# z tiles of the input projection interleaved with the thirds of the x projection, and the first softplus' raw values ahead of the column rows, in a selective-scan vision model

### Which function is being tuned?

```python
def vss_block(x, p):
    xn = layer_norm(x, n1g, n1b)
    xv, z = jnp.split(xn @ in_w, 2, axis=-1)          # input projection, both halves
    z = jax.nn.silu(z)
    xc = conv_general_dilated(xv (channels first), conv_w, 3x3, depthwise)
    xc = jax.nn.silu(xc + conv_b)
    xs = [x0, x1 (columns first), x0 reversed, x1 reversed]
    x_dbl = jnp.einsum('bkdl,kcd->bkcl', xs, xproj_w)  # x projection: dts, Bs, Cs
    delta = jax.nn.softplus(jnp.einsum('bkrl,kdr->bkdl', dts, dt_w) + dt_b)
    ys = ssm_scan(xs, delta, -exp(A_logs), Bs, Cs) + Ds * xs
    y = layer_norm(sum of the four directions) * z
    x = x + y @ out_w
    h2 = gelu(layer_norm(x, n2g, n2b) @ w1 + b1)
    return x + (h2 @ w2 + b2)
```

### What was edited?

TensorE issues the xv tiles first, as before. Then, for each xc tile t, it issues the z tile t of the input projection, waits for xc tile t, and issues that third of the x projection. Of the last third only the two matmuls by rows (q = 0) stand there. Then come the three matmuls of the first softplus' raw values, and after them the two matmuls by columns (q = 1) of the last third. ScalarE takes the z tiles in the same interleaving: two z halves, then the silu of one xc tile. The x projection sums now stand in PSUM banks 0, 1, 2 and 7, apart from the ring (3 to 6). No arithmetic is added or left out.

```diff
--- before.py
+++ after.py
@@ -132,6 +132,7 @@
         V0 = 4
         MEAN = [0, 1]
         VAR = [2, 7]
+        XD = [0, 1, 2, 7]
 
         def delta(kh):
             return work[:, 3 * (kh % 2):3 * (kh % 2) + 3, 0:HALF]
@@ -318,26 +319,35 @@
 
                     pe.wait_ge(win_loaded, 16 * it + 16)
                     g = 0
-                    for m in range(2 * DT):
+
+                    def project_in(m):
+
                         for j in range(NH):
                             pe.wait_ge(ln_out, 2 * e + j + 1)
-                            q = g - RING
+                            q = m * NH + j - RING
                             free = (xv_ready, it * IN_G // 2 + q + 1) if q < IN_G // 2 else (z_ready, it * IN_G // 2 + q - IN_G // 2 + 1)
-                            project(g, 128, lambda t: in_w[0:CP, t, m * 128:(m + 1) * 128],
+                            project(m * NH + j, 128, lambda t: in_w[0:CP, t, m * 128:(m + 1) * 128],
                                     lambda t: xn[0:CP, t, j * HALF:(j + 1) * HALF], CT, free if q >= 0 else None)
-                            g += 1
-
+
+                    def project_x(t, q):
+
+                        for j in range(NH):
+                            mm = pe.matmul(ps[:, XD[q * NH + j], :], xproj[:, q, t, :], walk(xc[:, t, :], q == 1, j),
+                                           start=t == 0, stop=t == DT - 1)
+                            if t == DT - 1:
+                                mm.then_inc(xd_summed, 1)
+
+                    for m in range(DT):
+                        project_in(m)
                     pe.wait_ge(wscan_loaded, 16 * it + 16)
-                    pe.wait_ge(z_ready, (it + 1) * (IN_G // 2))
                     pe.wait_ge(ln_rstd, 2 * e + 2)
                     for t in range(DT):
+                        project_in(DT + t)
                         pe.wait_ge(xc_ready, ONE + it * DT + t + 1)
                         for q in range(KP):
-                            for j in range(NH):
-                                mm = pe.matmul(ps[:, q * NH + j, :], xproj[:, q, t, :], walk(xc[:, t, :], q == 1, j),
-                                               start=t == 0, stop=t == DT - 1)
-                                if t == DT - 1:
-                                    mm.then_inc(xd_summed, 1)
+                            if t < DT - 1 or q == 0:
+                                project_x(t, q)
+                    g += IN_G
 
                     def unit(kh, i):
 
@@ -348,10 +358,12 @@
                         mm.then_inc(u_ready, 1)
 
 
+                    pe.wait_ge(z_ready, (it + 1) * (IN_G // 2))
                     pe.wait_ge(rows_ready, it * (KP * NH) + 1)
                     for d in range(DT):
                         pe.matmul(ps[:, V0 + d, :], dt_columns(0, d), x_rows(0, DTS, R + 1)[:, 0:HALF],
                                   start=True, stop=True).then_inc(v_ready, 1)
+                    project_x(DT - 1, 1)
                     pe.wait_ge(rows_ready, (it + 1) * (KP * NH))
                     unit(1, 0)
                     for k in range(K):
@@ -542,13 +554,11 @@
                             nc.scalar.activation(pad[:, 1 + j * HR:1 + (j + 1) * HR, 1:1 + W], src, ACT.Copy)\
                                 .then_inc(xv_ready, 1)
                             g += 1
-                    for m in range(DT):
+                    for d in range(DT):
                         for j in range(NH):
-                            nc.scalar.activation(z[:, m, j * HALF:(j + 1) * HALF], taken(g), ACT.Silu)\
+                            nc.scalar.activation(z[:, d, j * HALF:(j + 1) * HALF], taken(g), ACT.Silu)\
                                 .then_inc(z_ready, 1)
                             g += 1
-
-                    for d in range(DT):
                         act.wait_ge(conv_tap, ONE + it * (CONV_V * DT) + CONV_V * (d + 1))
                         nc.scalar.activation(xc[:, d, :], y[:, d, :], ACT.Silu, bias=conv_b[:, d:d + 1]).then_inc(xc_ready, 1)
                     load_exp_and_log()
@@ -556,7 +566,7 @@
                     def keep_rows(q, j):
 
                         act.wait_ge(xd_summed, it * (KP * NH) + q * NH + j + 1)
-                        nc.scalar.activation(xd[:, q, j * HALF:(j + 1) * HALF], ps[:, q * NH + j, :], ACT.Identity, bias=one_row)\
+                        nc.scalar.activation(xd[:, q, j * HALF:(j + 1) * HALF], ps[:, XD[q * NH + j], :], ACT.Identity, bias=one_row)\
                             .then_inc(rows_ready, 1)
 
                     keep_rows(0, 0)
```

### What does the profiler show before the change?

The page is one execution under the profiler, slowest core; times in us unless marked ns, Lnnn a source line. Parts: engine busy times, 40 slices in busy tenths (PEclk is TensorE's granted clock), DMA queues, the critical chain, the costliest instruction groups (busy, mean ns, idle before and its releaser), DMA issues.

```text
span 28393.0 us, 377928 instructions
## 1 busy us (share of the span) xinstructions
PE 24024.8 (85%) x77112; PEld 11738.0 (41%) x77112; DVE 22724.8 (80%) x19296; ACT 20405.6 (72%) x36044; POOL 20230.3 (71%) x10948
## 2 busy tenths in 40 slices
PE   8888888888888888888888888888888888888888
PEld 4444444444444444444444444444434444444443
DVE  8877777777887777877788777777778877777777
ACT  7777777777777777777677777777767777777776
POOL 7766677667777667766777767776777777667667
PEclk9999999999999999999999999999999999999999
DMA  2222222222222222222222222222222222222222
GB/s 80 70 69 69 69 69 69 69 69 65 80 70 69 69 69 69 70 69 68 65 80 70 69 69 69 70 69 69 69 66 79 70 69 69 69 69 69 69 68 64
DMA packets 1021174, 1983.04 MB, mean 70 GB/s; under 512 B 114832, under 2 KB 114960, under 8 KB 1014032
## 3 DMA queue, kind: packets, MB, share of 16 engines
q1 hardware_dynamic: 1019408, 1962.36, 22.2%
HBM read 1939.88 MB, written 22.02 MB: 69 GB/s over the span
## 4 chain that ended last, share of the span: by engine, by line
issue 24%; PE 23%; DVE 19%; POOL 19%; ACT 11%; POOLq 1%; DMA 1%; DVEq 1%; ACTq 0%; SPq 0%
POOL hb L1041 14%; PE ps L389 10%; DVE hb L864 10%; PE ps L305 7%; DVE y L810 4%; DVE hb L844 3%; ACT scaled L639 2%; ACT ps L668 2%; PE ps L382 2%; POOL work L1007 2%; ACT a_side L668 2%; POOL u_w L997 2%; ACT y L617 2%; PE ps L295 1%; PE ps L337 1%
## 5 line engine op out<-in xcount | busy, mean ns | idle before, releaser
L1041 POOL TENSOR_TENSOR hb<-hb,crep 128x1536 f32<-128x1536 f32 x4608 | 15883.4, 3454 | 1124.1 <-DVE hb L864 921.4
L389 PE MATMUL ps<-hb,cst 128*128 128x512 f32 x27648 | 13655.3, 632 | 2426.5 <-POOL hb L1041 1838.4
L389 PEld LDWEIGHTS ps<-hb,cst 128*128 128x128 f32 x27648 | 5129.9, 199 | 7978.7 <-issue 5513.6
L668 ACT ACTIVATE ps<-work,a_neg 128x512 f32<-128x512 f32 x6912 | 4710.7, 682 | 3156.1 <-DVE hb L864 2926.3
L639 ACT ACTIVATE scaled<-xnr,bt 128x384 f32<-128x384 f32 x9216 | 5437.4, 602 | 0.0
L864 DVE TENSOR_TENSOR_SCAN hb<-a_side,ps 128x512 f32<-128x512 f32 x3456 | 4013.5, 1203 | 1302.0 <-PE ps L382 1278.6
L1037 POOL COPY carry<-hb 128x3 f32 x2304 | 437.8, 190 | 6469.8 <-DVE hb L864 6469.8
L864 DVE TENSOR_TENSOR_SCAN hb<-a_side,carry,ps 128x512 f32<-128x512 f32 x3456 | 4215.9, 1261 | 787.1 <-PE ps L382 770.8
L668 ACT ACTIVATE a_side<-work,a_neg 128x512 f32<-128x512 f32 x6912 | 4746.2, 709 | 0.0
L382 PE MATMUL ps<-cst,scaled 128*128 128x128 f32 x27648 | 3966.1, 282 | 787.0 <-DVE hb L864 754.6
L382 PEld LDWEIGHTS ps<-cst,scaled 128*128 128x128 f32 x27648 | 3234.8, 144 | 2669.4 <-issue 1193.8
(11 more groups left out here) (120 smaller groups left out, 18931.0 us busy)
## 6 DMA issues: line engine op xcount, KB each, us to landing
crep<-rows_bc SPq DMA_DIRECT2D x4608, 256.0 KB, 3.1
brep<-rows_bc SPq DMA_DIRECT2D x2304, 256.0 KB, 3.2
wout<-w_out SPq DMA_DIRECT2D x36, 1641.0 KB, 7.0
wscan<-w_scan SPq DMA_DIRECT2D x36, 870.0 KB, 4.5
win<-w_in SPq DMA_DIRECT2D x36, 785.0 KB, 4.6
rows_bc<-xd SPq DMA_DIRECT2D x144, 128.0 KB, 2.0
x<-x_in SPq DMA_DIRECT2D x4, 768.0 KB, 5.7
out<-x SPq DMA_DIRECT2D x4, 768.0 KB, 4.3
```

What stands on the lines that cost most here:

```text
L389: mm = pe.matmul(ps[:, Y0 + d, :], ident, hb[:, m, d, :], start=start, stop=stop)
L668: nc.scalar.activation(to, delta(kh)[:, s % DT, :], ACT.Exp, scale=a_neg[:, bass.ds(k * N * DT + i * STEPS + s, 1)]).then_inc(exp_done, 1)
L1041: pool.tensor_tensor(hb[:, nn, :, :], hb[:, nn, :, :], spread_c(crep, nn), ALU.mult)\
```

### How long did it take before?

| what | value |
|---|---|
| median of 3 runs | 28389.23 us |
| lowest and highest | 28361.56 and 28426.15 us |
| profiled execution, its own time | 28394.81 us |
| its span in the trace | 28393.0 us |
| mean granted TensorE clock | 0.941 |
| busy: TensorE, VectorE, ScalarE, GpSimd | 85%, 80%, 72%, 71% |

### Faster or slower?

New time over old: 0.9974, so close to no change.

The changed kernel takes 28325.14 us (median of 13 runs, 28308.09 to 28370.75), against 28409.73 us for the kernel before (13 runs). The ratio is 0.9974, with a 95% interval of 0.9966 to 0.9982: 85 us, or 0.26%, faster. The profiled execution has a span of 28316.5 us, 76.5 us under that of the kernel before.

A forecast was written before the change was run, and what follows sets the result against it. It took the head's chain of waits through VectorE's convolution taps as fixed until the last xc tile; 2.6 us won after it, times 36, about 94 us, gave 28295 us, range 28240 to 28385.

The forecast's parts named there:

- only what follows the last xc tile can be won: Layer's head: the change leaves the taps alone until the last xc tile at 841.3 us; only later time can shrink.
- the chain of waits: In a layer's head, waits said to run through VectorE's convolution taps until the last xc tile at 841.3 us.
- the last third was slow by TensorE's clock: Last third of x projection: 7.20 us against 5.42 for the second, because TensorE idled 5.82 us and its clock fell.
- a rest gap of about 2 us: Ahead of the last third, z tile 2 fills 3.5 of 5.82 us; about 2.1 us left, full clock likely, not sure.
- the 3 us of the full clock: End of the head: at full clock the column rows are copied by about 850.7 instead of 853.75, 3 us gained.
- the 1 us of the half clock: End of the head: if the clock has fallen in the gap, about 1 us of gain is left.
- late z tiles: Ahead of the last xc tile: later z tiles may push that tile by up to 0.8 us.
- The order of raw values and column half: After the row half: tile 0's softplus runs beside the column matmuls instead of ahead of the column copies.
- The way to a slower end: Gaps before every third bring half clock, last third starts 2.6 us later: about +1.6 us a layer, 28447 us; slower 0.10.

The follow-up runs named there:

- the second pair of traces: Both kernels run again unedited on one chip: 28343.94 us with the change against 28403.13 us before, ratio 0.9980.

### Why was the prediction right?

The main cause of the 85 us is a head of the layer that is 2.58 us shorter in the mean of 36 layers (59.02 to 56.44 us from the first convolution tap to the first exponential of the scan). The scan starts 11.5 to 11.7 us after the column rows are copied to xd, with and without the change, and that copy ends 2.56 us earlier. Below, the row half and the column half are the two matmuls by rows and the two by columns of the last third of the x projection; the raw values are the three matmuls that feed the first softplus. The gain has three parts, read from two more kernels, in which unread matmuls fill TensorE's gaps:

- Full clock in the last third of the x projection: 1.71 us. Unread matmuls in the 5.8 us gap of the old kernel ahead of that third, and nothing else, shortened its head from 59.02 to 57.31 us.
- Raw values ahead of the column half, at full clock: 1.42 us. With the gaps filled the head is 57.31 us in the old order and 55.89 in the new one; with nothing filled and the z tiles between the thirds it is 57.81 and 56.44, a difference of 1.37. In the old order ScalarE ran the first tile's softplus ahead of the column copy, in the new one it does so while TensorE works on the column half.
- Later xc tiles and the half clock that is left: 0.55 us lost, the difference between the changed kernel, 56.44, and the same with its gaps filled, 55.89 us.

1.71 + 1.42 - 0.55 = 2.58. The sum closes by the way the parts are formed; what checks them is that the second part comes out nearly the same with other kernels (1.37).

Point by point:

- That only what follows the last xc tile can be won was right. The convolution taps, through which the chain of waits was said to run, take 33.78 us in every trace, and the last xc tile starts 33.81 us after the first tap at the earliest.
- That the last third was slow by TensorE's clock was right. In the old kernel TensorE idled 5.82 us ahead of it, started it at a granted clock of 0.50 and took 7.20 us; with the gap filled it took 5.42. The Trainium skill, "TensorE: Matmul & The Clock Gate", section "HAM oscillation — how this bites in real kernels", advises, for a matmul whose bursts are shorter than the waits between them, to restructure the loop so that TensorE stays warm. The traces agree: the third that follows the filled gap is 1.78 us shorter.
- That a rest gap of about 2 us would leave the clock whole was right in most layers, not in all. The last third began at full clock in 31 of 36 layers of the changed kernel, and in 32 in a second trace. In the five others of the first trace it began at half clock after a gap of 1.72 us, as short as any. The gaps ahead of the first two thirds, 1.7 to 2.9 us long, were followed by half clock in one of the two in every layer, mostly not at its start but while it ran: the row half of that third took 2.5 to 3.8 us instead of 1.98. The length of a gap alone, which is what the prediction went by, doesn't tell; what does was not found. The prediction had no ground on which the last third, which sets the end, would fare better than the first two, so that part of its success is luck.
- The size was right: 2.6 us a layer and 94 us in all, against 2.58 and 93 in the head. The 2.6 was chosen between the 3 us of the full clock, the 1 us of the half clock and up to 0.8 us for late z tiles, not summed, so its nearness to 2.58 is partly luck. The time itself, 28295 us, was 30 us too low: 20 of these are the kernel before, which 13 runs put at 28409.73 us and the first three at 28389.23.
- What the rest of the program would do was not in the prediction. The total gained less than the head, 85 us and 59 us in two comparisons on one chip each; in the traced executions the rest gave back 16.4 and 17.6 us. In the second pair of traces the last of the eight half-scans of a layer takes back 22.5: by the clock's dips in it, it took 75.6 us in place of 71.0 in 16 layers with the change and in 11 before. In the first pair the last half-scans are 10.3 us better with the change in sum, the seven ahead of them, whose lengths vary from layer to layer with a standard deviation of up to 1.3 us in each trace, are 19.2 us worse, and what stands outside the scans 7.5. In both pairs it is the second half-scan that is longer with the change (18 and 14 us in sum); whether the change costs it something is not shown, and what decides the lengths stayed open.
- The price of late z tiles, up to 0.8 us, held in the mean alone: the last xc tile started 0.40 us late in the mean, over 0.8 us late in 7 layers and 1.97 us late in the worst one (0.68 us, 19 layers and 2.18 us in a second trace).
- The order of raw values and column half was taken as a gain in itself, with about 1 us left at half clock. That step holds only in part. In the five layers of the changed kernel whose last third began at half clock, the head was still 1.5 us shorter (57.53 us): the clock had risen by the time of the raw values, which took 2.84 us. With the raw values moved ahead alone and the z tiles left where they were, so behind the old gap of 5.8 us, the clock stayed at half through the raw values in 32 of 36 layers, they took 5.4 us, the column half stood behind them, and the head was 0.93 us longer in the mean, the total 62 us longer (ratio 1.0022).
- The way to a slower end, half clock in all thirds and z tiles that delay them by 2.6 us, did not come: the second and the third z tile, which stand behind the thirds, ran at full clock in all 36 layers (3.61 us), also where the third ahead of them had run at half clock.

### What carries over to other kernels?

Read the granted clock in the stretch that sets the end before you reorder matmuls there: here the same reordering gained 1.4 us a layer at full clock and lost 0.9 behind a gap of 5.8 us, where most layers kept half clock through the matmuls that had been moved ahead. A gap as short as 1.7 us is no promise: it was followed by full clock in some layers and by half clock in others. Work that must be done anyway and can wait is worth moving into such a gap; a filler that nothing reads is a cheap way to measure beforehand what the clock is worth. When a gain is a few microseconds in each of many repetitions, compare the stretch itself in the traces, layer by layer, since clock dips elsewhere move the total by as much.

### What did the runs show of the hardware?

- A reading by columns hides much of the clock. At half clock the row half and the column half of a third, as many matmuls each, took 3.78 and 3.79 us (with the raw values moved ahead and the old gap left). At full clock the row half took 1.98 us, and of a whole third in 5.42 us that leaves some 3.4 for the column half, whose moving operand steps through a row-major tile. So the full clock gives back 1.8 us in the row half and about 0.35 in the column half. The Trainium skill, "Advanced Engine Details and Errata", section "Memory Cachelines", says that SBUF accesses which each touch another cacheline are penalised. The trace agrees in the direction; no run here shows the mechanism.
- In one order, 12.9 us of work did not bring the clock back. With the raw values moved ahead and the old gap of 5.8 us left ahead of the last third, it stayed at 0.50 in the second layer for 12.9 us from the start of the third, in which TensorE was not idle, through the row half, the raw values and the column half. In the old order, behind the same gap, it rose to 1.00 in that layer 5.6 us after the third had begun. What decides between the two was not tried.
- The last half-scan of a layer takes 71.0, about 74 or 75.6 us, with the busy times of VectorE, ScalarE and GpSimd unchanged, by how the clock dips in it (mean granted clock 1.00 in one of 71.0 us and 0.93 in one of 75.6).
